# A top-p threshold from a band of 32 values with fewer bisection passes, in place of eight values

**Trace summary.** One profiled execution on the slowest core, in us unless ns is written; L12 is line 12 of the kernel. 1 busy time (PEld: TensorE's weight loads), 2 busy tenths in 40 slices (PEclk: granted clock), 3 DMA queues, 4 the chain that ended last, 5 costly groups with the idle time before them and its releaser, 6 DMA issues.

```text
span 4301.1 us, 47315 instructions
## 1 busy us (share of the span) xinstructions
PE 3043.8 (71%) x13600; PEld 1523.8 (35%) x13650; DVE 3139.2 (73%) x4955; ACT 1776.8 (41%) x2456; POOL 1243.2 (29%) x1437
## 2 busy tenths in 40 slices
PE   4379999999999999654655767555657566755676
PEld 3244444444444444322222323222323232322332
DVE  4588788788878878528787767868677766787672
ACT  3344444444444544233443434343434443444431
POOL 3201000100000100012434544444533445334451
PEclk6689999999999999876877888777878878877788
DMA  4212112212221222140100001000000100001000
GB/s 156 66 42 84 66 69 73 77 64 73 77 73 61 76 75 69 53 157 1 41 24 24 24 33 40 24 24 24 27 30 24 40 24 28 29 27 37 24 25 33
DMA packets 101745, 217.20 MB, mean 50 GB/s; under 512 B 25524, under 2 KB 42164, under 8 KB 94897
## 3 DMA queue, kind: packets, MB, share of 16 engines
q1 hardware_dynamic: 101552, 215.44, 14.7%
HBM read 136.17 MB, written 79.23 MB: 50 GB/s over the span
## 4 chain that ended last, share of the span: by engine, by line
issue 37%; POOLq 21%; PE 19%; DVE 14%; POOL 4%; DMA 1%; another core or an unknown queue 1%; ACT 1%; SPq 1%; DVEq 1%; ACTq 0%
DVE masked L744 7%; POOLq L444 6%; POOLq L413 4%; POOLq L415 2%; PE pZ L1014 2%; PE pL L1049 2%; PE pT L1059 2%; PE pA L1076 2%; PE pA L1077 2%; PE pA L1078 2%; PE pR L1077 2%; PE pR L1078 2%; PE pR L1076 2%; POOL more_cols L436 2%; POOLq L446 2%
## 5 line engine op out<-in xcount | busy, mean ns | idle before, releaser
L744 DVE SCALAR_TENSOR_TENSOR masked<-E,cols 128x3327 bf16<-128x3327 f32 x342 | 1270.2, 3714 | 22.0 <-issue 0.5
L553 ACT ACTIVATE ring<-pT 128x512 f16<-128x512 f32 (+1 forms) x546 | 307.1, 566 | 1071.3 <-PE pT L1059 1071.3
L1059 PE MATMUL pT<-ident,E 128*128 128x128 f32 x1352 | 240.9, 313 | 659.7 <-DVE cols L942 600.3
L1076 PE MATMUL pA<-XA,ring 128*128 128x512 f16 x1352 | 532.6, 394 | 0.0
L1077 PE MATMUL pA<-XA,ring 128*128 128x512 f16 x1352 | 530.2, 392 | 0.0
L1078 PE MATMUL pA<-XA,ring 128*128 128x512 f16 x1352 | 527.1, 390 | 0.0
L1049 PE MATMUL pL<-K,qs 128*128 128x512 bf16 (+1 forms) x1042 | 301.0, 439 | 281.2 <-DMA qs<-q_dram 232.3
L408 POOL TENSOR_TENSOR more_cols<-more_cols 128x1 f32<-128x1 f32 x100 | 186.5, 1865 | 1066.8 <-ACT unread L542 1066.8
L730 DVE TENSOR_SCALAR_CACHE_REDUCE E<-pL 128x512 f32<-128x512 f32 (+1 forms) x364 | 230.5, 653 | 350.3 <-PE pL L1049 346.2
L540 ACT ACTIVATE unread<-E,more_cols 128x3327 uint8<-128x3327 f32 x100 | 307.1, 3071 | 364.5 <-POOL more_cols L422 363.7
L1059 PEld LDWEIGHTS pT<-ident,E 128*128 128x128 f32 x1352 | 189.2, 161 | 747.0 <-issue 528.9
(11 more groups left out here) (176 smaller groups left out, 5031.8 us busy)
## 6 DMA issues: line engine op xcount, KB each, us to landing
AD<-rt_dram SPq DMA_DIRECT2D x26, 1664.0 KB, 6.9
AD<-in_adj_dram SPq DMA_DIRECT2D x25, 1663.5 KB
rt_dram<-ring SPq DMA_DIRECT2D x156, 256.0 KB, 2.0
zt<-h_plus_z SPq DMA_DIRECT2D x52, 256.0 KB, 2.7
h_plus_z<-XN SPq DMA_DIRECT2D x26, 256.0 KB, 2.1
xa_next<-xah SPq DMA_DIRECT2D x26, 256.0 KB, 2.0
h_plus_z<-zt SPq DMA_DIRECT2D x26, 256.0 KB, 2.1
XA<-xa_next SPq DMA_DIRECT2D x2, 3328.0 KB, 20.6
```

Of the source, the lines that this page charges most:

```text
L553: nc.scalar.activation(ring[slot][:, 0:m, 0:P], pT[bank][:, 0:m, :], ACT.Copy).then_inc(hi_made, 1)
L744: nc.vector.scalar_tensor_tensor(out=choice[:, 0:N], in0=E[par][:, 0:N], scalar=c["t"], in1=E[par][:, 0:N], op0=ALU.is_gt, op1=ALU.mult, a ...
L1059: last = nc.tensor.matmul(pT[bank][:, b % GB, :], src[:, b * P:(b + 1) * P], ident[:, :], is_transpose=True, start=(b % GB == 0), stop=Fal ...
L1076: nc.tensor.matmul(acc[:, :], whi, xhi, start=(b == 0), stop=False)
```

**Starting point.**

| | before |
|---|---|
| measured, median of 3 (lowest to highest) | 4305.0 us (4302.53 to 4305.1) |
| span of the profiled execution | 4301.1 us |
| busy PE / DVE / ACT / POOL over the span | 71% / 73% / 41% / 29% |
| 280 to 1700 us (first step): PE / DVE busy, granted PE clock | 1315.8 / 1153.8 us of 1420, 0.99 |
| 1900 to 4250 us (second step): PE / DVE / ACT / POOL busy, granted PE clock | 1435.4 / 1738.8 / 968.4 / 1022.3 us of 2350, 0.79 |
| bisection passes on DVE (L744) | 342, 1270.2 us busy |
| peels in the second step (L852) | 6 |

**Task.**

```python
def _adj_from_feats(Xa, W1, W2, W3):
    logits = (Xa @ W1) @ W2 @ (Xa @ W3).T / TAU
    order = jnp.argsort(-logits, axis=1)
    vals = jnp.take_along_axis(logits, order, axis=1)
    csum = jnp.cumsum(jax.nn.softmax(vals, axis=1), axis=1)
    k_i = jnp.sum(csum < P_TOP, axis=1) + 1
    keep = jnp.arange(n)[None, :] < k_i[:, None]
    ...
    return jax.nn.softmax(masked, axis=1)
R = S / S.sum(axis=1, keepdims=True)          # S = adj + eye
for s in range(2):
    A = _adj_from_feats(Xa, W1, W2, W3)
    Xf = R @ Xf
    Xa = A @ Xa
    Z = Z + (Xf @ U1s[s] + Xa @ U2s[s])
Y = X + Z                                      # then a layer norm, and x is added
```

**Change tried.** The number of bisection passes falls from 7 to 4 in the first step and from 10 to 8 in the second (of which ScalarE and GpSimd do four, as before). The band that is left is eight times and four times as wide (in the logarithm), and 32 values below its upper end are looked at in place of 8: the eight largest of each of eight parts of the row, and of these 64 the 32 largest, by four rounds of maximum and replacement. `floor` holds the largest of the eighth values; a threshold not above it is flagged. The next logits are taken after the last remaining pass.

```diff
-    PASSES = (7, 10)
+    PASSES = (4, 8)
     LEVELS = 4
-    TAKE = (5, 8)
+    TAKE = (3, 7)
+    WIN, PARTS = 32, 8
...
-            def eight_below(par):
+            def window_below(par):
                 c, e = col, E[par]
                 for h, (a, b) in enumerate(((0, HALF), (HALF, N))):
                     nc.vector.scalar_tensor_tensor(out=masked[:, 0:b - a], in0=e[:, a:b], scalar=c["hi"], in1=e[:, a:b],
                                                    op0=ALU.is_le, op1=ALU.mult, accum_out=c["tmp"] if h == 0 else c["tmp2"])
                     dve.drain()
-                    nc.vector.max(v16[:, 8 * h:8 * h + 8], masked[:, 0:b - a])
+                    width = HALF * 2 // PARTS
+                    for k in range(PARTS // 2):
+                        m = h * (PARTS // 2) + k
+                        nc.vector.max(best[:, 8 * m:8 * m + 8], masked[:, k * width:min(b - a, (k + 1) * width)])
                     dve.drain()
-                nc.vector.max(v8, v16)
                 nc.vector.tensor_tensor(c["mass_hi"], c["tmp"], c["tmp2"], ALU.add)
-                dve.drain()
+                nc.vector.tensor_reduce(floor, best.rearrange("p (m k) -> p m k", k=8)[:, :, 7], AX.X, ALU.max)
+                for k in range(WIN // 8):
+                    v8 = v_win[:, 8 * k:8 * k + 8]
+                    nc.vector.max(v8, best)
+                    if k < WIN // 8 - 1:
+                        dve.drain()
+                        nc.vector.match_replace(best, v8, best, -1.0)
+                        dve.drain()
                 nc.vector.tensor_tensor(c["mass_hi"], S[par], c["mass_hi"], ALU.subtract)
                 dve.drain()
...
-                nc.vector.tensor_tensor(c["v_star"], c["tmp"], v8[:, 7:8], ALU.max)
+                nc.vector.tensor_scalar(c["v_star"], c["tmp"], v_win[:, WIN - 1:WIN], floor, ALU.max, ALU.max)
...
+                nc.vector.tensor_tensor(c["gap"], floor, c["v_star"], ALU.is_ge)
...
-                nc.vector.tensor_scalar(c["far"], c["tmp"], 2.0, None, ALU.is_lt)
+                nc.vector.tensor_scalar(c["far"], c["tmp"], 2.0, c["gap"], ALU.is_lt, ALU.max)
```

**Predicted.** It took the second step as bound by a GpSimd-SyncE-TensorE-ScalarE loop that VectorE's passes slow, the first mostly by TensorE. Savings of 120, 50, 40 and 12 us, about 220, gave 4083 us; allowing for moved stalls, 4105 us, range 4030 to 4190.

**Effect.** Change in run time: -4.4%.

The kernel takes 4111.3 us in place of 4303.8 us (medians of four runs each): a ratio of 0.9559, with a 95% interval from 0.9545 to 0.9572.

What follows compares the result with a forecast made beforehand.

Steps and rivals of the forecast that it cites:

- the main mechanism: Second step: VectorE's search is not in the loop but slows it, holding GpSimd operations that start beside its passes.
- the shorter period: Second step: two passes fewer per tile save 3.3 us and 1.6 us, together 4.9 us for 25 tiles, about 120 us.
- the peels: Second step: six repeats of window and count cost perhaps 10 us each; a richer window avoids most, saving 50 us.
- the first step: Three passes (12.9 us) leave each tile, 2.7 us come; TensorE is nearly always busy, waiting 34.9 us for VectorE: 40 us gained.
- the starts: The two searches that run alone at the start of a step get shorter, giving about 12 us.
- The finish: Second step, GpSimd's end of a tile: meets four passes, not five; 4.3 us less, about 1 us returns, so 3.3 us.
- The levels: Second step, behind the logits: a 4.3 us pass goes, 2.7 us of maxima come; GpSimd's stalls end 1.6 us earlier.
- The slower side: First step: a row overfilling the wider band in most tiles forces exact counts (about 22 us), near 4480 us; slower: chance 0.06.

**Why the prediction was right.**

The forecast was 4105 us, within 4030 to 4190, and faster with a chance of 0.90; the time is 4111.3 us. The direction and the main mechanism held. The sum of its terms, 220 us, was 28 us too large for the 192 us measured, and terms missed to both sides: the shorter period gave 86 us for 120, the peels 64 for 50, the first step 18 for 40 and the starts 18.5 for 12, and some 5 us fell in the first and last periods of the second step.

**The main cause: fewer passes in the second step, felt through GpSimd.** With ten passes put back there and all else kept, the kernel took 4274.0 us, 162.7 us more than with eight, and the regular period (the mean time per tile where no peel falls) went from 83.45 to 90.4 us. The step's loop runs from the moved threshold through GpSimd's finish of a tile, the load of the next queries, the logits, the exponentials and four sums with GpSimd's levels back to the moved threshold. VectorE's bisection is not in it, and VectorE waits about 11 us per tile for the logits; but an operation of GpSimd that starts beside a pass ends when the pass ends. One extra pass in VectorE's idle time made the finish 28.2 us long in place of 25.0 and the kernel 78.6 us longer. A maximum of 3.63 us at the same place left the finish at 25.0 us, the regular period at 83.55 us and the kernel at 4117.0 us, between 4110.9 and 4122.0.

The Trainium skill, "GPSIMD Engine Reference", section "Key points", says that GpSimd shares its SBUF interfaces with VectorE and contends with VectorE instructions in a two-port mode or with two SBUF inputs. The traces agree as far as they go: the pass has two tensor inputs in SBUF and held an operation for 3.41 us that otherwise takes 0.23, and the maximum, with one, left it at 0.20.

**The finish: right.** I counted 3.3 us less for four passes in place of five. In the regular periods it went from 28.2 to 25.0 us, so 3.2.

**The levels: mis-sized.** I counted 1.6 us less per tile, by moving every hold with VectorE's end. The four levels of the regular periods fell only from 37.9 to 37.1 us (means), so 0.8. Every second tile took 36.2 us; the others stayed at about 37.9. In one of these VectorE paused 1.72 us ahead of a one-column operation, a pause that the kernel before does not have there, and its last two row operations still held GpSimd for 2.65 and 3.66 us. Another 0.4 us was lost between the finish and the first level. These pieces give 3.6 us; by the starts of ScalarE's writes the period fell by 3.8 us, and not 4.9: 86 us over 23 periods, where the forecast had 120 us over 25.

**The peels: right, and larger.** I counted 50 us for most of six peels, the repeats of window and count. One is left, and the cost fell from 80 to 16 us. With ten passes and the window of 32 none was left, so the wider window removes them. It is not free: it adds 2.6 us on VectorE ahead of the count (2.7 forecast), and with ten passes it lengthened the regular period from 87.2 to 90.4 us. The window therefore gained little by itself in this step: from tile 2 to tile 25 it took 2079.2 us with ten passes and the wide window, 2085.8 before and 1935.4 with eight passes. It gained by allowing fewer passes.

**The first step: the term that failed.** I took 40 us from TensorE's wait for VectorE and put a flagged tile at nothing. The periods without a flag gave 61.4 us: the alternating 61 and 64 us became a steady 59.4, a length that the first tiles had before the change too. Then one tile in which a row was flagged took 43.2 us back and left 18.2 us net: VectorE counted there, repeated window and count lower down, and counted again. I had put such a count at about 22 us. I had told of a band that overfills as the way to a slower kernel, but only for most tiles; one tile in 26 already took more than two thirds of this step's gain. That fewer passes, with the logits taken behind the last of them, and not the wider window gave it is shown by the kernel with the seven passes and their place of taking put back: 63.4 us per tile, and no flagged tile. Whether that row had more than 32 values in its band or more than eight in one part was not tried.

**The starts.** I counted 12 us for the two searches that run alone; they gave 11.5 and 7.0 us, 18.5 in all. The first of the two is rough: in three other kernels with the same program up to there that stretch took from 246.8 to 254.7 us, where 252.2 us is read here.

**The slower side.** An exact count in most tiles of the first step did not come, and nothing else near 4480 us did. The 4480 us do not follow from the figures given: 26 tiles at 22 us are 572 us, which on the forecast sum of 4083 us would end near 4655.

**What to carry to other kernels.**

When an engine off the loop gets less work, look at what it holds up on a neighbour: here 3.7 us of VectorE in idle time cost over 3 us per tile or nothing, depending on the instruction. Price such holds by which operation meets which, and when: of the same prefix sum of 7.09 us, GpSimd paid 2.90 us in one kernel and 6.80 in another, by how long after its start GpSimd's operation began. When a quick path becomes wider, count what one miss costs in periods: one flagged tile of 26 paid back 43 of 61 us.

**What the runs showed of the hardware that was not expected.**

In every second tile of the second step VectorE sat idle for about 1.7 us, with no wait that the profile shows, ahead of a one-column operation late in the tile (12 times, 21.4 us in all, in the kernel after). With the extra pass the pause stood at an earlier line (L908, 24.5 us in 12 times), with the extra maximum at one between them (L910, 26.2 us in 12 times). In all 36 of these pauses the trace has one packet of 8 KB in the queue that the page calls "q14 instruction", and it lands 1.3 to 1.6 us before VectorE goes on; of the 26 pauses of about 1.35 us behind the reading of a flag in the kernel after, 25 have none. This points to VectorE waiting for its own program, but no run tested it. Of two neighbouring tiles of the kernel after, the one with the pause took 37.8 us for its four levels, the one without it 36.2 us.

A hold on GpSimd ends with the VectorE instruction: the ends agree within 0.1 us in the pairs read above (2821.61 and 2821.55, 2862.81 and 2862.83, 2943.41 and 2943.36). VectorE was slowed too: in the kernel after, a first pass of a tile, which began at 2804.42 while GpSimd's L431 ran (2803.88 to 2805.14), took 4.21 us in place of 3.69.
